# Attention: x of the pair three ahead scaled by ScalarE at a pair's end, from a scale and a shift that GpSimd makes

## The diff under test

At a pair's end ScalarE writes the scaled x, as rs * x + shift, where VectorE wrote (x - mean) * rs. VectorE writes the negated mean beside the variance, and GpSimd multiplies it by the reciprocal deviation to make the shift. This holds for the 13 pairs of x made in the loop of pairs (the fourth to the sixteenth); the first three are scaled as before, ahead of the loop. The scaling now waits for the shift and for TensorE's transposes of the pair of x before it, VectorE's moments for the shift before, and GpSimd's power for the scaled x before. The ScalarE loop of pairs ends one pair earlier, and that pair stands written out after it without the scaling.

```diff
--- before.py
+++ after.py
@@ -31,6 +31,7 @@
 CW = 2 * HF * D // P // NCHUNK
 GT = 4
 NG = 2 * NP // GT
+AHEAD = 3
 LN_EPS = 1e-5
 GAMMA_EPS = 1e-6
 
@@ -96,6 +97,8 @@
         mv = sb(keep, "mv", [P, 2, 2])
         ve = sb(keep, "ve", [P, 2])
         rs = sb(keep, "rs", [P, 2])
+        less_mean = sb(keep, "less_mean", [P, 2])
+        shift = sb(keep, "shift", [P, 2])
 
         NT = 2 * NP
         xs_tiles = xs[:].rearrange("p i s d -> p (i s) d")
@@ -105,13 +108,14 @@
         g_ve = sb(keep, "g_ve", [P, GT])
         g_xt = sb(keep, "g_xt", [P, 2, DB, GT * P], f16)
         g_rs = sb(keep, "g_rs", [P, GT])
-        aseq, ve_ready, rs_ready, xn_ready = (sem("a_" + n) for n in ("ln_seq", "ve_ready", "rs_ready", "xn_ready"))
+        aseq, ve_ready, rs_ready, xn_ready, shift_ready = (sem("a_" + n) for n in (
+            "ln_seq", "ve_ready", "rs_ready", "xn_ready", "shift_ready"))
         s_x1 = sem("x1_loaded")
         pieces, fseq = sem("f_pieces_made"), sem("f_dve_seq")
         gseq, g_ve_ready, g_rs_ready, g_xn_ready, g_xt_prod, g_xt_hi, g_xt_ready = (sem("f_" + n) for n in (
             "ln_seq", "ve_ready", "rs_ready", "xn_ready", "xt_product", "xt_hi", "xt_ready"))
 
-        def norm_x(i):
+        def norm_x(i, for_act=False):
 
             for s in range(2):
                 last = nc.vector.bn_stats(st[:, s, :], xs[:, ds(i, 1), s, :].rearrange("p a n -> p (a n)"))
@@ -122,6 +126,8 @@
                 last = nc.vector.bn_aggr(mv[:, s, :], st[:, s, :])
             last.then_inc(aseq, 1)
             nc.vector.wait_ge(aseq, 2 * i + 2)
+            if for_act:
+                nc.vector.tensor_scalar(less_mean[:], mv[:, :, 0], -1.0, None, ALU.mult)
             nc.vector.tensor_scalar(ve[:], mv[:, :, 1], LN_EPS, X_SCALE ** -2, ALU.add, ALU.mult).then_inc(ve_ready, 1)
 
         def scale_x(i):
@@ -129,6 +135,14 @@
             for s in range(2):
                 nc.vector.tensor_scalar(xn[:, s, :], xs[:, ds(i, 1), s, :].rearrange("p a n -> p (a n)"),
                                         mv[:, s, 0:1], rs[:, s:s + 1], ALU.subtract, ALU.mult).then_inc(xn_ready, 1)
+
+        def scale_x_on_act(i):
+
+            nc.scalar.wait_ge(shift_ready, i - AHEAD + 1)
+            nc.scalar.wait_ge(xt_prod, 2 * i)
+            for s in range(2):
+                nc.scalar.activation(xn[:, s, :], xs[:, ds(i, 1), s, :].rearrange("p a n -> p (a n)"), ACT.Identity,
+                                     bias=shift[:, s:s + 1], scale=rs[:, s:s + 1]).then_inc(xn_ready, 1)
 
         def norm_group(g, tiles=range(GT), rest=True):
 
@@ -600,7 +614,10 @@
 
                         def rstd(i):
                             pool.wait_ge(ve_ready, i + 1)
+                            pool.wait_ge(xn_ready, 2 * i)
                             g.tensor_tensor(rs[:], ve[:], neg_half[:, 0:2], ALU.pow).then_inc(rs_ready, 1)
+                            pool.wait_ge(rs_ready, i + 1)
+                            g.tensor_tensor(shift[:], less_mean[:], rs[:], ALU.mult).then_inc(shift_ready, 1)
 
                         def ternarize(m, k):
                             i = 2 * m + k
@@ -783,7 +800,7 @@
                             a.activation(wf[:, k], wf[:, k], ACT.Abs,
                                          accum_out=asum[:, 2 * i + k:2 * i + k + 1]).then_inc(abs_done, 1)
 
-                        def one_pair(i, q_ahead=True, x_ahead=True, sums=False):
+                        def one_pair(i, q_ahead=True, x_ahead=True, sums=False, norm_ahead=True):
                             exp(i, 0)
                             if sums and i:
                                 abs_sum(i, 0)
@@ -809,15 +826,18 @@
                             o_high(i, 1)
                             if sums and not i:
                                 abs_sum(i, 1)
+                            if norm_ahead:
+                                scale_x_on_act(i + AHEAD)
 
 
                         a.copy(wo[:, 0], wo_r).then_inc(wo_hi, 1)
                         for i in range(PW):
                             one_pair(i, sums=True)
-                        with act.Fori(PW, NP - 2) as i:
+                        with act.Fori(PW, NP - 3) as i:
                             one_pair(i)
-                        one_pair(NP - 2, x_ahead=False)
-                        one_pair(NP - 1, q_ahead=False, x_ahead=False)
+                        one_pair(NP - 3, norm_ahead=False)
+                        one_pair(NP - 2, x_ahead=False, norm_ahead=False)
+                        one_pair(NP - 1, q_ahead=False, x_ahead=False, norm_ahead=False)
 
                     @block.vector
                     def _(dve):
@@ -908,7 +928,9 @@
                                 thresholds()
                             if norm_ahead:
                                 dve.wait_ge(x_in, 16 * i + 32)
-                                norm_x(i + 3)
+                                if not first:
+                                    dve.wait_ge(shift_ready, i)
+                                norm_x(i + AHEAD, for_act=True)
                             elif x_ahead:
                                 norm_group(0, (0, 1), rest=False)
                             elif q_ahead:
@@ -933,11 +955,9 @@
                                 group_low(2, V1)
                                 group_low(3, T1)
                             norm_o(i, 1)
-                            if norm_ahead:
-                                scale_x(i + 3)
-                            elif x_ahead:
+                            if not norm_ahead and x_ahead:
                                 weight_pieces()
-                            elif q_ahead:
+                            elif not norm_ahead and q_ahead:
                                 scale_group(0, (0, 1))
                             if q_ahead:
                                 add_branch(i, 0)
```

## The computation

```python
def _layernorm(x, axis=-1, eps=1e-05):
    m = jnp.mean(x, axis=axis, keepdims=True)
    v = jnp.var(x, axis=axis, keepdims=True)
    return (x - m) / jnp.sqrt(v + eps)
...
        q = (query @ w_q.T).reshape(B, T_q, N_HEADS, HEAD_DIM)
        k = (kv_source @ w_k.T).reshape(B, T_kv, N_HEADS, HEAD_DIM)
        v = (kv_source @ w_v.T).reshape(B, T_kv, N_HEADS, HEAD_DIM)
        scale = HEAD_DIM ** (-0.5)
        attn = jax.nn.softmax(jnp.einsum('bqhd,bkhd->bhqk', q, k) * scale, axis=-1)
        out = jnp.einsum('bhqk,bkhd->bqhd', attn, v).reshape(B, T_q, D_MODEL)
        return out @ w_o.T
...
        h = jnp.einsum('btd,hd->bth', x, absmean(W_fc))
        h = jax.nn.gelu(h, approximate=False)
        h = layernorm(h, ln_w, ln_b)
        return jnp.einsum('bth,dh->btd', h, absmean(W_proj))
    x = x + jnp.tanh(g_xattn[0]) * _L0_xattn_ref(_layernorm(x, axis=-1), ctx_1024, L0_xattn_w_q, L0_xattn_w_k, L0_xattn_w_v, L0_xattn_w_o)
    x = x + jnp.tanh(g_ffn[0]) * _L0_ffn_ref(_layernorm(x, axis=-1), L0_ffn_W_fc, L0_ffn_ln_w, L0_ffn_ln_b, L0_ffn_W_proj)
```

## The kernel as it stood

| | |
|---|---|
| median of three runs | 856.61 us (856.27 to 858.28) |
| the profiled execution's own time | 857.52 us |
| its span in the trace | 855.6 us |
| TensorE matmuls busy in the span | 825.1 us (96%) |
| VectorE busy | 723.3 us (85%) |
| ScalarE busy | 413.0 us (48%) |
| GpSimd busy | 406.4 us (48%) |

### Its profile

One profiled execution on the slowest core, in us unless ns is written; L12 is line 12 of the kernel. 1 busy time (PEld: TensorE's weight loads), 2 busy tenths in 40 slices (PEclk: granted clock), 3 DMA queues, 4 the chain that ended last, 5 costly groups with the idle time before them and its releaser, 6 DMA issues.

```text
span 855.6 us, 15781 instructions
## 1 busy us (share of the span) xinstructions
PE 825.1 (96%) x5872; PEld 503.8 (59%) x5872; DVE 723.3 (85%) x1058; ACT 413.0 (48%) x675; POOL 406.4 (48%) x304
## 2 busy tenths in 40 slices
PE   5889999999999999989999999999999999999997
PEld 4577777777777788744454454544544544545443
DVE  7799899999999989868959959869689599597696
ACT  2366554444333334445536545365275365453651
POOL 2320007988888800013726636437247266363372
PEclk9899999999999999999999999999999999999999
DMA  8056440111111000000000000000000000000001
GB/s 286 1 198 227 170 169 26 50 51 51 53 50 53 12 0 1 2 1 1 1 0 13 38 1 13 38 0 25 25 0 37 12 12 37 0 12 37 1 25 74
DMA packets 16545, 38.53 MB, mean 45 GB/s; under 512 B 1664, under 2 KB 2176, under 8 KB 16512
## 3 DMA queue, kind: packets, MB, share of 16 engines
q1 hardware_dynamic: 16512, 38.09, 12.4%
HBM read 29.69 MB, written 8.39 MB: 45 GB/s over the span
## 4 chain that ended last, share of the span: by engine, by line
PE 54%; issue 1%; DVE 0%; ACT 0%; POOL 0%; POOLq 0%; ACTq 0%
PE Z L1090 26%; PE R L1101 25%; PE SB L1115 1%; PE SB L1082 1%; PE XB L1082 1%; PE XB L1123 0%; DVE t L1228 0%; POOL s L1056 0%; POOLq L1011 0%; PE SB L1130 0%; DVE t L1252 0%; PE XB L1131 0%; ACT gw L1174 0%; ACT gf L1168 0%; ACTq L1011 0%
## 5 line engine op out<-in xcount | busy, mean ns | idle before, releaser
L1101 PE MATMUL R<-wt,gw 128*128 128x512 f16 x1024 | 236.7, 379 | 0.0
L1056 POOL TENSOR_TENSOR s<-s,sq 128x512 f32<-128x512 f32 x112 | 161.0, 1437 | 128.2 <-ACT sq L1179 128.1
L1168 ACT ACTIVATE gf<-Z 128x512 f32<-128x512 f32 x128 | 75.6, 591 | 213.8 <-PE Z L1090 213.8
L1101 PEld LDWEIGHTS R<-wt,gw 128*128 128x128 f16 x1024 | 100.2, 98 | 113.2 <-issue 0.8
L1205 DVE SCALAR_TENSOR_TENSOR gw<-gf,wsc,gw 128x512 f16<-128x512 f32 x128 | 124.1, 969 | 46.6 <-ACT gw L1174 46.5
L1213 DVE TENSOR_TENSOR s<-s,gf 128x512 f32<-128x512 f32 x112 | 144.9, 1294 | 0.6
L1090 PE MATMUL Z<-g_xt,wt 128*128 128x512 f16 x512 | 117.9, 379 | 1.1 <-PEq L562 1.1
L1090 PE MATMUL Z<-g_xt_odd,wt 128*128 128x512 f16 x512 | 117.7, 379 | 0.0
L1174 ACT ACTIVATE gw<-gf,wsc 128x512 f16<-128x512 f32 x128 | 92.4, 722 | 4.4
L681 PE MATMUL psum<-wo,ot 128*128 128x512 f16 x384 | 88.2, 379 | 6.6 <-DVE ot L852 6.6
L196 PE MATMUL psum<-xt,wq 128*128 128x256 f16 x768 | 91.4, 273 | 0.7 <-DVE pr L952 0.7
(11 more groups left out here) (149 smaller groups left out, 1121.9 us busy)
## 6 DMA issues: line engine op xcount, KB each, us to landing
xs<-x SPq DMA_DIRECT2D x16, 512.0 KB, 5.6
wt<-w_ffn SPq DMA_DIRECT2D x8, 1024.0 KB, 5.4
wc<-w_ffn SPq DMA_DIRECT2D x16, 512.0 KB, 3.2
out<-ob SPq DMA_DIRECT2D x28, 256.0 KB, 2.0
wt<-wk_t SPq DMA_DIRECT2D x1, 1024.0 KB, 6.3
wt<-wq_t SPq DMA_DIRECT2D x1, 1024.0 KB, 8.5
wt<-wv_t SPq DMA_DIRECT2D x1, 1024.0 KB, 11.5
wt<-wo_t SPq DMA_DIRECT2D x1, 1024.0 KB, 13.3
```

What stands on the lines that cost most here:

```text
L1056: g_.tensor_tensor(s12[:, 1], s12[:, 1], sq[:, h % 4], ALU.add).then_inc(s2_done, 1)
L1101: last = mm(R[tt][:, :], gw[:, a, h, tt * P:(tt + 1) * P], wpr[:, h, :], start=(h == 0 and a == 0), stop=(h == HB - 1 and a == 1))
L1168: a_.activation(gf[:, h % GR], Z[h % NZ][:, :], ACT.Gelu, scale=1.0 / X_SCALE).then_inc(gelu_done, 1)
```

## On the chip

The kernel now needs 0.76% less time.

| | before | after |
|---|---|---|
| median | 856.50 us (856.27 to 858.28, 4 runs) | 850.52 us (849.49 to 851.10, 4 runs) |
| ratio after to before | | 0.9924, 95% interval 0.9907 to 0.9942 |
| profiled execution's own time | 857.52 us | 849.49 us |
| its span | 855.6 us | 847.8 us |

The change makes the kernel faster. The ratio is worth 856.5 * 0.0076 = 6.5 us, with an interval of 5.0 to 8.0 us; I had forecast 5.2 us. The median of the four runs, 850.52 us, lies just inside it.

The account below looks back on a forecast made before the run. TensorE was taken to bound the attention stage, waiting 5.2 us in six waits for VectorE's low half behind the slow scaling. 856.6 - 5.2 = 851.4 us; predicted 851.5 us, range 850.4 to 854.0.

Parts of the forecast that it names:

- What bounds the stage: Attention stage, 100 to 340 us: TensorE bounds it, waiting only for VectorE's low half, 5.2 us in six waits.
- the wait goes whole: Projection at pair's end, six pairs beside GpSimd's weight work: without VectorE's scaling, the 0.87 us wait vanishes entirely.
- The size, 5.2 us for the six waits: Six pairs beside GpSimd's weight work: TensorE freed of 5.2 us; the other seven pairs gain nothing.
- The price of what is added: Pair's end: two ScalarE operations of 0.6 us each, leaving 3.4 us idle; GpSimd's product at most 0.72 us; neither pressed.
- The way to slower: ScalarE, 13 pairs: function table swaps overrun its 3.4 us, 1 us late each, 864.4 us; slower by over 0.3% 0.04.

## Afterwards

### Why the prediction was right in its direction and short in its size

The main cause of the gain, worked out with periods (from one start of a projection to the same start one pair later): in the kernel before, six pairs took 21.16 us and one 20.23 us because VectorE's two scalings of x, slowed by GpSimd's comparison beside them to 2.63 us (1.71 us in the one), stood ahead of the low half of the transposed attention output that TensorE's projection needs. After the change these seven take 20.12 to 20.13 us. That is 6 * 1.04 + 0.10 = 6.3 us, and it is all of the difference between the two attention stages. With GpSimd's comparisons cut to 32 columns the scalings were fast in their old place and all these pairs took 20.12 to 20.13 us, so it is GpSimd's work beside them that slows them. The medians went from 856.50 to 850.52 us, the ratio is 0.9924 (0.9907 to 0.9942).

**What bounds the stage, and that the wait goes whole: right.** The prediction held that TensorE waits for the low half in six pairs and nowhere else, and that the scaling is what makes it wait. After, TensorE has no wait between 100 and 340 us. With the scaling on ScalarE and neither the negated mean nor the shift made, so that GpSimd's comparison comes 0.2 us later against VectorE than before and not 0.5 us, the kernel took 850.26 us: taking the scaling off VectorE is enough.

**The size, 5.2 us for the six waits: the step that failed.** The prediction summed the idle time that the waits view shows, 0.87 us a pair. The pairs were longer by 1.04 us. In a pair without a wait the projection starts 1.59 us after the scores (312.88 to 314.47 us), though the scores are shown with a duration of 1.75 us: the records overlap by 0.16 us. In a slow pair it starts 2.62 us after them (228.24 to 230.86 us), and the idle time is counted only from the end of the record. So each wait hides 0.16 us. The scores, in a slow and in a fast pair of the kernel before:

```profile
228.24 1.75 PE L209 MATMUL psum<-kd,q 128*128 128x308 f16 x18
...
312.88 1.75 PE L209 MATMUL psum<-kd,q 128*128 128x308 f16 x18
```

One pair besides, where the scaling took 1.71 us, was 0.10 us longer with no wait shown at all. 6 * 0.17 + 0.10 = 1.1 us were left out, and with them the sum is 856.5 - 6.3 = 850.2 us. The range's lower end of 850.4 us stood on the short sum, so it did not hold the 850.0 us that the ratio gives. 850.4 and 850.0 us are closer than the runs can tell apart: the interval of the ratio is 848.5 to 851.5 us. That the sum was short by 1.1 us rests on the periods, not on the runs' times.

**The price of what is added: right, with room to spare.** ScalarE's two operations took 1.50 us, 0.3 us above the estimate of 1.2, and its idle time before the exponential fell from 4.63 to 2.54 us. GpSimd's product took 0.20 us, and GpSimd still idles 1.62 us before the power. The way to slower, a swap of function tables at ScalarE, did not come.

**The part that the prediction did not see: a second way to the same gain.** It took the slow scaling as a property of the stretch in which GpSimd works, and compared only a pair in that stretch with one behind it. The trace of the kernel before already held the counterexample, the first pair beside GpSimd's comparisons, in which the two scalings began 1.04 us into the comparison and took 1.00 us:

```profile
143.19 2.93 POOL L612 TENSOR_SCALAR wa<-wc,tc 128x1024 f32<-128x1024 f32 x1
144.23 1.00 DVE L130 TENSOR_SCALAR xn<-xs,mv,rs 128x512 f32<-128x512 f32 x2
```

With the scaling put back on VectorE and the rest of the change kept, the kernel took 850.79 us, and the two scalings 0.99 us in the middle of GpSimd's work. With the two new operations of 128x2 GpSimd's comparison comes 0.5 us later against VectorE, and the scaling, which before began 1.75 us into a comparison of 2.85 us, began 1.23 us into it. The kernel before with four idle one-column products on GpSimd and nothing else changed took 850.63 us. So the change removes the wait twice over: it takes the scaling away, and it moves GpSimd so that the scaling would not have been slow. Nothing had to be moved off VectorE.

**What stays open.** That the slowdown depends on the time within the comparison is shown. What GpSimd does in the parts in which VectorE is held is not. Nor did a run have the scaling on ScalarE with GpSimd's comparison exactly where it was before: in the run without negated mean and shift it came 0.2 us later. 1.5 us of the 7.8 us between the two profiled spans lie in the opening, where a DMA landed 0.46 us sooner and the granted clock was higher; two kernels with the opening of before show the higher clock too, and one with the opening of after the lower, so this is put down to the execution and not to the change.

### What to carry to other kernels

A wait is worth the change of the period, from one start to the next in an undisturbed and in a disturbed round, not the idle time shown: overlapping records hid 0.16 us of each 1.04 us here. When an operation of VectorE takes two and a half times as long beside GpSimd, look at when within GpSimd's instruction it begins before moving it elsewhere: a delay of 0.5 to 0.9 us on GpSimd's stream bought as much as moving 13 pairs of operations to another engine. It also means that such a gain is fragile, since a shift of less than 0.1 us was enough here to turn a fast scaling into a slow one (started 1.66 us into the comparison it took 0.54 us, at 1.73 us 1.40 us), and any small operation added to GpSimd or VectorE can bring that about.

### What the runs showed of the hardware that was not expected

The time of one 128x512 float32 scaling on VectorE depends on its start within GpSimd's 128x1024 comparison. Gathered from the single instructions of four kernels (the kernel before, the one with the scaling put back, the one with it doubled, the one with it behind the low half) and the one with GpSimd later:

| start within the comparison, us | duration, us |
|---|---|
| 0.26 | 1.13 |
| 0.62 | 0.77 |
| 0.76 | 0.63 |
| 0.85 to 1.68 | 0.53 to 0.54 |
| 1.73 to 1.76 | 1.37 to 1.40 |
| 1.93 | 1.36 |
| 2.10 | 1.25 |
| 0.2 into the next, which itself took 3.01 | 1.33 |

Those that began at 0.26, 0.62 and 0.76 us all end 1.39 or 1.40 us into the comparison, as if they had been let in at 0.85 us. Those that began at 1.75 us end 3.13 us after its start, as if let in at 2.6 us, shortly before its end at 2.85. Those that began at 1.93 and 2.10 us, in comparisons of 3.01 and 3.08 us, likewise end 0.28 us behind the comparison's end. The table is of comparisons of this one shape; no run has another. In the kernel with the scaling put back the comparison beside the fast scalings took 3.11 us instead of 2.85, so GpSimd was held for 0.26 us there; with a start at 0.86 us it was not held at all (2.85 us).

The Trainium skill (SBUF — State Buffer, "Who interferes with whom") says that VectorE in its two-port mode and GpSimd take a shared pair of ports as a lock, and that whoever issues first has it "for the whole instruction". That the two hold each other up agrees with this case: 1.35 us beside the comparison, 0.54 us without. That the lock lasts the whole instruction does not: by that rule no scaling that begins inside a comparison and needs the pair could take 0.54 us, and here those that began 0.85 to 1.68 us into it all did. The measurement decides. In which mode VectorE ran the scaling, no row shows.

The kernel with each scaling done twice showed what a longer wait can cost beyond itself: after 2.58 to 2.60 us of idle time the next twelve products of TensorE took 4.18 to 4.45 us instead of 2.75 in four pairs, with a granted clock of 0.50 (1.2 GHz) for 3.4 us. In three other pairs, after waits as long, the clock stayed at 1.00, and the 0.87 us waits of the kernel before left it there in all six.
